# The last token group's feed-forward in two halves, and six result tiles from TensorE products instead of four

**Trace summary.** How to read it: one execution, slowest core, us unless ns; L and a number is a source line. 1 busy time by engine, 2 the same in 40 slices (tenths; PEclk the granted TensorE clock), 3 DMA queues, 4 the chain that set the end, 5 groups by cost and what they waited for, 6 DMA issues and landing times.

```text
span 262.4 us, 5940 instructions; the slowest of 8 cores (258.1 to 262.4 us)
## 1 busy us (share of the span) xinstructions
PE 232.8 (89%) x2240; PEld 162.7 (62%) x2240; DVE 200.1 (76%) x540; ACT 189.6 (72%) x298; POOL 174.9 (67%) x148
## 2 busy tenths in 40 slices
PE   1539897999979999999999999999999999999772
PEld 0427455788846677678776777788789554442230
DVE  3769887959899979878788888777458898999102
ACT  2066761666879788989999898999855686667850
POOL 1154957755069879997989879899967001292892
PEclk9999999999999999999999999999999999999999
DMA  5999999200000000340000700007003300003036
GB/s 130 226 280 271 268 202 174 38 0 2 0 0 2 2 0 5 50 75 0 2 0 7 118 0 2 2 4 121 2 2 61 63 0 0 2 1 120 2 120 240
DMA packets 13678, 17.03 MB, mean 65 GB/s; under 512 B 3441, under 2 KB 12786, under 8 KB 13650
## 3 DMA queue, kind: packets, MB, share of 16 engines
q1 hardware_dynamic: 11392, 13.44, 20.9%
q0 software_dynamic: 2112, 3.15, 7.4%
q10 hardware_dynamic: 146, 0.07, 0.1%
HBM read 10.36 MB, written 3.15 MB: 51 GB/s over the span
## 4 chain that ended last, share of the span: by engine, by line
PE 71%; DVE 13%; DMA 5%; issue 3%; SPq 3%; ACT 2%; POOL 1%; DVEq 0%; ACTq 0%; POOLq 0%
PE ps L627 9%; PE ps L734 8%; PE ps L572 7%; PE ps L657 6%; PE ps L662 6%; PE ps L660 6%; PE ps L664 6%; DMA wide<-in_x 5%; PE ps L611 5%; PE ps L768 3%; PE ps L583 3%; PE ps L759 3%; DVE mxp L1312 2%; PE ps L545 2%; PE ps L602 2%
## 5 line engine op out<-in xcount | busy, mean ns | idle before, releaser
L1651 POOL TENSOR_TENSOR pool<-pool 128x1024 f16<-128x1024 f32 x46 | 100.1, 2202 | 14.7 <-ACT pool L1001 14.4
L1307 DVE TENSOR_REDUCE mxp<-ps 128x1 f32<-128x512 f32 x96 | 64.5, 690 | 11.3 <-PE ps L572 9.4
L1001 ACT ACTIVATE pool<-ps 128x1024 f32<-128x1024 f32 x56 | 56.9, 1030 | 1.7 <-PE ps L627 1.7
L997 ACT ACTIVATE pool<-ps 128x1024 f16<-128x1024 f32 x46 | 47.4, 1029 | 12.9 <-PE ps L627 12.9
L660 PE MATMUL ps<-vs,pool 128*128 128x97 f16 x368 | 52.8, 206 | 0.4 <-DVEq L1236 0.4
L662 PE MATMUL ps<-vs,pool 128*128 128x96 f16 x368 | 52.7, 207 | 0.0
L664 PE MATMUL ps<-vs,pool 128*128 128x97 f16 x368 | 52.6, 206 | 0.0
L1039 ACT ACTIVATE pool<-ps,gelu_scale 128x512 f32<-128x512 f32 x48 | 30.9, 692 | 13.5 <-PE ps L759 13.5
L662 PEld LDWEIGHTS ps<-vs,pool 128*128 128x128 f16 x368 | 35.8, 97 | 6.8
L660 PEld LDWEIGHTS ps<-vs,pool 128*128 128x128 f16 x368 | 35.5, 97 | 5.8 <-issue 0.9
L572 PE MATMUL ps<-ks,qs 96*128 96x512 bf16 x96 | 36.5, 382 | 0.9 <-DVE mxp L1307 0.8
(11 more groups left out here) (181 smaller groups left out, 466.1 us busy)
## 6 DMA issues: line engine op xcount, KB each, us to landing
xtok<-in_xtok SPq DMA_DIRECT2D x7, 768.0 KB, 14.4
xtok<-shift_row POOLq DMA_DIRECT2D x4, 768.0 KB, 6.7
wide<-in_x SPq DMA_DIRECT2D x8, 192.0 KB, 14.0
out<-xtok SPq DMA_DIRECT2D x2, 768.0 KB, 3.8
out<-xtok SPq DMA_DIRECT2D x3, 384.0 KB, 3.1
xtok<-in_xtok SPq DMA_DIRECT2D x4, 192.0 KB, 4.4
wp_raw<-in_w_proj_t SPq DMA_DIRECT2D x1, 576.0 KB, 8.6
fc_raw<-in_fc_t SPq DMA_DIRECT2D x3, 192.0 KB, 9.6
```

The lines of the kernel that those rows point to most:

```text
L997: act.activation(p_hi[:, i % RING, :].rearrange("p (h n) -> p h n", h=KPU), scores, ACT.Exp, scale=SCALE).then_inc(high_act, 1)
L1001: act.activation(p32[:, i % RING, :].rearrange("p (h n) -> p h n", h=KPU), scores, ACT.Exp, scale=SCALE).then_inc(exp_done, 1)
L1307: v.tensor_reduce(mxp[:, t, c:c + 1], ps[:, MAX_BANKS[n % 2], :], AX.X, ALU.max).then_inc(mx_free, 1)
L1651: g.tensor_tensor(p_lo[:, i % RING, :], p32[:, i % RING, :], p_hi[:, i % RING, :], ALU.subtract).then_inc(low_pool, 1)
```

**Timings so far.**

| what | value |
|---|---|
| median of 3 | 262.72 us (262.48 to 263.27) |
| profiled execution | 264.16 us |
| span of its slowest core (core 4) | 262.4 us; the cores 258.1 to 262.4 |
| busy | PE 232.8 (89%), DVE 200.1 (76%), ACT 189.6 (72%), POOL 174.9 (67%) |
| ACT, 128x1024 activation (L1001) | 1030 ns each |
| in group 3: four down products (L768), each in float32, 128x512 | 1.06 us together |
| in group 3: copy of z by ACT (L1046), 128x512 | 0.60 us |
| 232.0 to 244.3 us | PE 10.68, DVE 11.33, ACT 8.68, POOL 6.75 of 12.3 us |
| 244.3 to 254.5 us | PE 8.34, DVE 0.29, ACT 8.29, POOL 10.05 of 10.2 us |
| 254.5 to 262.4 us | PE 2.85, DVE 2.23, ACT 0.00, POOL 3.22 of 7.9 us, DMA 56% |

**Reference program.**

```python
x = x + conv(ln_c(x))                 # attention on 96 of 384 channels, projection, batch norm
t = to_tokens(x)                      # each core: 2048 tokens of 384 channels
w_fc   = kron(c_fc_1, c_fc_2)         # (1536x32) x (1x12)
w_proj = kron(c_proj_1, c_proj_2)     # (32x1536) x (12x1)
t = t + gelu(ln_t(t) @ w_fc.T) @ w_proj.T
```

**Change tried.** Group 3 becomes two parts of two tiles. `PARTS` lists five parts: three whole groups and the two halves. Each half has its own turning of u, twelve up products and GELUs of 256 columns, down products and copy of z, so there are 60 steps where there were 48. VectorE finishes the first half's u ahead of tiles 2 and 3 of the group, and copies the first half's turned u between those two tiles. Tiles 2 and 3 of group 2 are also made by products (L792) and added by VectorE. Four of the six result products are put into the stream, at steps 45, 46, 56 and 57. The turning of z of group 2 moves from step 44 to 50. GpSimd adds 10 tiles instead of 12, with spreading and adding interleaved tile by tile, and still begins group 1 when all of u is split. The order of the stores follows.

```diff
-PRODUCTS_AHEAD = (6, 6, 6, 0)
+PRODUCTS_AHEAD = (6, 6, 6, 0, 0)
...
-DOWN_AFTER, Z_COPY_AFTER, Z_TURN_AT, LAST_TURN_AT = 6, 15, (19, 31, 44), (6, 8, 10)
-RESULT_AT = ()
+DOWN_AFTER, Z_COPY_AFTER, Z_TURN_AT, LAST_TURN_AT = 6, 15, (19, 31, 50), (6, 8, 10)
+RESULT_AT = (45, 46, 56, 57)
...
-RESULTS_POOL = 3
+RESULTS_POOL = NG * TPC - 6
+
+PARTS = tuple((q, 0, TPC) for q in range(NG - 1)) + ((NG - 1, 0, TPC // 2), (NG - 1, TPC // 2, TPC // 2))
+NP = len(PARTS)
...
+def part_columns(p):
+    q, first, count = PARTS[p]
+    return slice(first * P, (first + count) * P)
...
             sp.wait_ge(out_pool, TPC)
             store(0, TPC)
+            sp.wait_ge(out_dve, 2)
+            store(RESULTS_POOL, 2)
+            sp.wait_ge(out_pool, TPC + TPC // 2)
+            store(TPC, TPC // 2)
+            sp.wait_ge(out_dve, 4)
+            store(RESULTS_POOL + 2, 2)
             sp.wait_ge(out_pool, 2 * TPC)
-            store(TPC, TPC)
-            sp.wait_ge(out_dve, 1)
-            store((NG - 1) * TPC, 1)
-            sp.wait_ge(out_pool, 2 * TPC + TPC // 2)
+            store(TPC + TPC // 2, TPC // 2)
+            sp.wait_ge(out_dve, 6)
+            store(RESULTS_POOL + 4, 2)
+            sp.wait_ge(out_pool, RESULTS_POOL)
             store(2 * TPC, TPC // 2)
-            sp.wait_ge(out_dve, 2)
-            store((NG - 1) * TPC + 1, 1)
-            sp.wait_ge(out_dve, TPC)
-            store((NG - 1) * TPC + 2, TPC // 2)
-            sp.wait_ge(out_pool, 3 * TPC)
-            store(2 * TPC + TPC // 2, TPC // 2)
             sp.wait_ge(stored, 16 * 7)
...
-            def turn_u(q):
-
-                pe.wait_ge(u_split, (q + 1) * 4)
-                if q >= 1:
+            def turn_u(p):
+
+                q, first, count = PARTS[p]
+                pe.wait_ge(u_split, (p + 1) * 4)
+                if p >= 1:

                     pe.wait_ge(xt_copied, NG * KT)
-                for t in range(TPC):
+                if p == NP - 1:
+                    pe.wait_ge(ut_copied, p)
+                    pe.wait_ge(zt_copied, 2)
+                for t in range(first, first + count):
                     last = pe.transpose(bank16(u_bank(q), F16)[0:3 * DR, t * P:(t + 1) * P], us[:, q % 2, t, :], ident_h[:, :])
                 last.then_inc(ut_ready, 1)

-            def up(q, j):
-
-                n = q * JT + j
+            def up(p, j):
+
+                n, q, cols = p * JT + j, PARTS[p][0], part_columns(p)
                 if j == 0:
-                    pe.wait_ge(ut_copied, q + 1)
+                    pe.wait_ge(ut_copied, p + 1)
                     pe.wait_ge(wp_ready, 2)
                 if n < len(UP_BANKS):

                     pe.wait_ge(xt_copied, 2 * KT + n + 1)
                 pe.wait_ge(g_ready, n + 1)
-                mm(ps[:, UP_BANKS[n % len(UP_BANKS)], :], fc1[:, j * P:(j + 1) * P], uc[:, q % 2, :], start=True, stop=True
-                   ).then_inc(h_ready, 1)
-
-            def down(q, r):
-
-                pe.wait_ge(g_ready, q * JT + 4 * r + 4 + len(UP_BANKS))
-                if r == 0 and q >= 1:
-                    pe.wait_ge(z_copied, q)
+                mm(ps[:, UP_BANKS[n % len(UP_BANKS)], 0:PARTS[p][2] * P], fc1[:, j * P:(j + 1) * P], uc[:, q % 2, cols],
+                   start=True, stop=True).then_inc(h_ready, 1)
+
+            def down(p, r):
+
+                cols = part_columns(p)
+                pe.wait_ge(g_ready, p * JT + 4 * r + 4 + len(UP_BANKS))
+                if r == 0 and p >= 1:
+                    pe.wait_ge(z_copied, p)
                 for c in range(4):
-                    last = mm(ps[c * DR:(c + 1) * DR, Z_BANK, :], p1t[:, 4 * r + c, :], gel[:, 4 * r + c, :],
+                    last = mm(ps[c * DR:(c + 1) * DR, Z_BANK, cols], p1t[:, 4 * r + c, :], gel[:, 4 * r + c, cols],
                               start=(r == 0), stop=(r == JT // 4 - 1), tile_position=(0, c * DR))
                 last.then_inc(down_done, 1)
...
-                q, t = RESULTS_POOL + n // TPC, n % TPC
-                pe.wait_ge(z_copied, q + 1)
+                q, t = divmod(RESULTS_POOL + n, TPC)
+                pe.wait_ge(z_copied, NG - 1 if q < NG - 1 else NG if t < TPC // 2 else NP)
                 if n == 0:
                     pe.wait_ge(p2_ready, 1)
                 if n < len(TILE_BANKS):
                     pe.wait_ge(x1_ready, NG * TPC + n + 1 - len(TILE_BANKS))
                 else:
                     pe.wait_ge(out_dve, n + 1 - len(TILE_BANKS))
-                mm(ps[:, result_bank(q, t), 0:C], zs[q % 2][:, t * P:(t + 1) * P], p2_parts[:, :], start=True, stop=True
+                mm(ps[:, result_bank(n), 0:C], zs[q % 2][:, t * P:(t + 1) * P], p2_parts[:, :], start=True, stop=True
                    ).then_inc(result_ready, 1)

             def phase_c():
                 products = chain(*(project(q) for q in range(1, NG)))
-                for n in range(NG * JT + DOWN_AFTER + 9 - JT):
-                    q, j = divmod(n, JT)
-                    if j == 0 and q < NG:
-                        turn_u(q)
-                        for _ in range(PRODUCTS_AHEAD[q]):
+                for n in range(NP * JT + DOWN_AFTER + 9 - JT):
+                    p, j = divmod(n, JT)
+                    if j == 0 and p < NP:
+                        turn_u(p)
+                        for _ in range(PRODUCTS_AHEAD[p]):
                             next(products)
-                    if q < NG:
-                        up(q, j)
+                    if p < NP:
+                        up(p, j)
                     if n in LAST_TURN_AT:
                         turn_input(NG - 1, LAST_TURN_AT.index(n), TURN_BANK)
                     if n < len(PRODUCTS_AT):
@@ -810,11 +824,11 @@
                     if n in RESULT_AT:
                         result(RESULT_AT.index(n))
                     done, step = divmod(n - DOWN_AFTER, 4)
-                    if step == 0 and 0 <= done < NG * JT // 4:
+                    if step == 0 and 0 <= done < NP * JT // 4:
                         down(*divmod(done, JT // 4))
                     if n in Z_TURN_AT:
                         turn_z(Z_TURN_AT.index(n))
-                for n in range(len(RESULT_AT), (NG - RESULTS_POOL) * TPC):
+                for n in range(len(RESULT_AT), NG * TPC - RESULTS_POOL):
                     result(n)
-            def gelu(q, j):
-
-                n = q * JT + j
+            def gelu(p, j):
+
+                n, cols = p * JT + j, part_columns(p)
                 act.wait_ge(h_ready, n + 1)
-                if q >= 1 and j % 4 == 0:
-
-                    act.wait_ge(down_done, (q - 1) * (JT // 4) + j // 4 + 1)
-                act.activation(gel[:, j, :], ps[:, UP_BANKS[n % len(UP_BANKS)], :], ACT.Gelu, scale=gelu_scale[:, 0:1]).then_inc(g_ready, 1)
-
-            def copy_z(q):
-
-                act.wait_ge(down_done, (q + 1) * (JT // 4))
-                if q >= 2:
-                    act.wait_ge(zt_ready, q - 1)
-                act.activation(zs[q % 2], ps[:, Z_BANK, :], ACT.Copy).then_inc(z_copied, 1)
+                if 1 <= p < NG and j % 4 == 0:
+
+                    act.wait_ge(down_done, (p - 1) * (JT // 4) + j // 4 + 1)
+                act.activation(gel[:, j, cols], ps[:, UP_BANKS[n % len(UP_BANKS)], 0:PARTS[p][2] * P], ACT.Gelu,
+                               scale=gelu_scale[:, 0:1]).then_inc(g_ready, 1)
+
+            def copy_z(p):
+
+                q, cols = PARTS[p][0], part_columns(p)
+                act.wait_ge(down_done, (p + 1) * (JT // 4))
+                if 2 <= p < NG:
+                    act.wait_ge(zt_ready, p - 1)
+                act.activation(zs[q % 2][:, cols], ps[:, Z_BANK, cols], ACT.Copy).then_inc(z_copied, 1)
...
-                if t >= 1:
+                follows = t not in [first for group, first, count in PARTS if group == q]
+                if follows:
                     tile_moments(q, t - 1)
...
+            def normalise(p):
+
+                q, first, count = PARTS[p]
+                tile_moments(q, first + count - 1)
+                v.wait_ge(c_moments, q * TPC + first + count)
+                v.tensor_scalar(cvar[:, q % 2, first:first + count], cmv[:, q % 2, first:first + count, 1], LN_FFN_EPS, None,
+                                ALU.add).then_inc(c_var, 1)
+                fold_tile(q, first + count - 1)
...
-                for q in range(1, NG):
+                for q in range(1, NG - 1):
                     for t in range(TPC):
                         residual(q, t)
                         if t == 0 and q >= 2:
@@ -1497,10 +1519,20 @@
                     if q >= 2:
                         copy_zt(q - 2)
                     split_u(q)
+                residual(NG - 1, 0)
+                copy_u(NG - 2)
+                residual(NG - 1, 1)
+                normalise(NG - 1)
+                split_u(NG - 1)
+                residual(NG - 1, 2)
                 copy_u(NG - 1)
-                copy_zt(NG - 2)
```

(92 more changed lines are left out.)

**Outcome.** Run time went up by 0.99%.

The changed kernel takes 265.12 us (median of 4, 264.49 to 266.87), the kernel before 262.75: the ratio is 1.0099, interval 1.0061 to 1.0138. It is slower by about 2.6 us by the ratio and 2.4 by the medians. The profiled execution is one of 266.87 us, with a span of 265.1 us on core 1 (cores 260.5 to 265.1).

A forecast was written before the change was run, and what follows sets the result against it. ScalarE's GELUs, then the tail, were taken to set the last operation, with GpSimd as close: +1.1 us there, less 0.6 of queue, 0.5 us slower. Forecast 263.2 us, 8 in 10 between 261.6 and 264.8.

The forecast's parts named there:

- The earlier start: Group 3's first half: operand turned at about 242.8, copied by 243.2, GELUs start near 243.6, 1.1 us sooner.
- The second half's operand: VectorE copies the first half's operand before the last tile, whose 4.9 us then starts at 243.2; operand ready near 248.0.
- The GELU's cost: ScalarE in group 3: 0.39 us per 256-column GELU against 0.61 for 512; twice twelve are 9.4 us instead of 7.3.
- The starving: Four product results and one turn moved into TensorE's stream starve ScalarE some 1.2 us, last GELU over at 255.7.
- The tail: Behind the last GELU: down product 0.5, copy 0.4, two results 1.4, addition 0.6; ends about 258.9, before 258.0.
- The sum: Whole kernel: +1.1 us on the last operation, less 0.6 of queue, 0.5 us slower.
- GpSimd: GpSimd waits for all operands, begins group 1 at 248.0, not 243.4; six tiles take 10.6 us, ending 258.7, before 257.7.
- the prediction's way to a faster time: TensorE absorbs moved products without starving, GpSimd runs quicker, stores end right behind: 261.4 us; faster by over 0.3%: 0.24.
- The queue: Last two stores leave at 259 to 259.6, a 384 KB one lands 3.1 later; less queued data returns 0.6 us.

**Why the prediction was wrong.**

Slower was forecast at 0.38, no more likely than no change within 0.3%, and slower came true; the size, 0.5 us to 263.2, did not: 265.12 us, above the range of 261.6 to 264.8.

**The main cause.** What TensorE, ScalarE and VectorE do one after another, from ScalarE's copy of z of group 1 to VectorE's last addition, takes 2.49 us longer (20.11 to 22.60 us). 1.83 of that is the four result products placed among the GELUs: with them left out, and the halves kept, the stretch was 20.77 us. With only the pair at steps 56 and 57 it was 21.56, so that pair costs 0.8 us and the pair at 45 and 46 another 1.0. The remaining 0.66 us is what halving costs net, after all that it gives back. Behind the last addition 0.4 us were returned (4.4 to 4.0 us), where 1.5 could have been: with the last two stores exchanged the kernel took 264.16 us beside 265.53. That makes 2.1 us on the chain, of the 2.4 to 2.6 measured (the interval of the ratio is 1.6 to 3.6 us).

**The earlier start: right.** The prediction had the first half's GELUs begin 1.1 us sooner, near 243.6. The first of them begins at 244.20, which is 243.6 after the 0.6 us of shift, and the first up product is issued at 243.88, 1.05 us ahead of the 244.33 before.

**The second half's operand: right, and it did not matter.** It was forecast for 248.0, since VectorE copies the first half's operand before it takes the last tile. It came at 248.28 - 0.6 = 247.7. But TensorE took it up at 250.18, 1.9 us after it was ready, since it runs its program in order and had result products to do first. With one pair of products less that delay was 0.85 us.

**The GELU's cost: right in size.** 0.39 us for 256 columns was estimated; 0.40 was measured. The 0.61 for 512 columns was 2.44 / 4 and counts the end of the last GELU; they follow each other at (2.44 - 0.69) / 3 = 0.58. The Trainium skill, page "ScalarE: Activation LUTs", section "Rules for kernel authors", gives about 0.3 us for each activation (with a bias that is a [128,1] operand) and about 0.83 ns for each element. The trace agrees in the slope, (689 - 477) / 256 = 0.83 ns, and gives 477 - 212 = 265 ns for the fixed part of one instruction's duration; at 0.40 us apart, neighbours overlap a little. Doing each GELU of the last group of the kernel before in two instructions cost 1.37 us on the chain, less than the doubled fixed part, as ScalarE had 0.3 us of waiting to fill and such GELUs followed each other at 0.37 us.

**The starving: the step that failed.** The prediction had ScalarE starve for 1.2 us by four result products and a turning of z. ScalarE waited 2.8 us for TensorE among the half-width GELUs: 0.96 by the first pair of result products, 0.28 and 0.31 by the second and 0.70 by the turning of z, 2.25 us for what the 1.2 stood for. Two more waits, 0.29 ahead of the copy of z of group 2 and 0.30 at the second half's turning of u, were not in the forecast. Behind each wait the small overlap of two GELUs is lost as well, so that the four products alone cost 1.83 us. The last GELU ended at 257.74 - 0.6 = 257.1, forecast 255.7, and the last addition at 260.5, forecast 258.9.

The estimate gave the products a cost without looking at how far TensorE can run ahead. The up products rotate over three banks, so it is at most three GELUs ahead: about 1.2 us of half-width GELUs, 1.75 of whole ones. In the changed kernel the two result products at steps 45 and 46 and a down step behind them leave room for a single up product, from 247.94 to 250.06, 2.1 us; the GELU behind them waits 0.96. Halving is not the reason: in the kernel before, group whole, one such pair takes TensorE from 250.14 to 252.74, 2.6 us, and lengthened the chain by 1.28 us, more than either pair does after halving. Nor do TensorE's busy shares tell the two kernels apart: 12.48 us of 14.60 after (243.9 to 258.5 us) and 6.87 of 8.04 before (244.76 to 252.80), 85% in both.

**The tail: right.** From the last GELU to the last addition 3.2 us were forecast and 3.35 measured (5.28 before).

**The sum.** Some of its steps do not add up: 243.6 and 10.4 make 254.0 and not 254.5 (and one of the two copies of z comes after the last GELU), the four terms of the tail make 2.9 and not 3.2, and 258.9 is 0.9 and not 1.1 later than 258.0. Each of these slips makes the forecast later, so it is by luck nearer to the measured time than its own terms are.

**GpSimd: right, and it did not set the end.** Its last addition came at 258.5, forecast 258.7. It was no longer level with VectorE, but 2 us ahead. It did not run quicker beside an idle VectorE, as the prediction's way to a faster time had it: its six tiles took 10.75 us, forecast 10.6. Where GpSimd kept twelve tiles with the halves, it did set the end: its last addition came 24.14 us after the copy of z, and the kernel took 265.67 us.

**The queue: the second miss.** The last two stores were to leave at 259 to 259.6; they left at 261.1 and 261.5, or 260.5 and 260.9 after the shift. The prediction did not follow the order of the waits in the store queue: tiles ready at 259.10 stood behind the wait for VectorE at 261.09, with the DMA engines idle for 2 us. It had 0.6 us returned; 0.4 was.

What was only inferred: that the lead of three banks is what a run of TensorE work has to fit in is read from the rows and the program; no run placed the same products apart, or moved them away from the down step.

**What to carry to other kernels.**

Before work is moved from the tail into a stream of two engines, lay it beside the lead that the feeding engine can have there. Here that was three up products, 1.2 us of half-width GELUs or 1.75 us of whole ones, while two result products with a down step took 2.1 to 2.6 us; each pair cost 0.8 to 1.3 us, with and without halving. A shorter tail is worth only what the chain ahead of it doesn't lose: halving cut the tail by 1.9 us, and the last GELU came 4.4 us later, 2.6 of it by halving and 1.8 by the moved products. Lay in-order stores out by when their tiles are finished in the trace; one exchanged wait was worth 1.2 us here.

**What the runs showed of the hardware.**

On some cores TensorE's granted clock falls from 2.4 to 1.2 GHz in this stretch. In the changed kernel's profiled execution six cores ran the distance in 22.60 to 22.61 us, and cores 6 and 7 in 24.12 and 24.23, with the clock at the lower level for about 3 us. Core 6:

```profile
246.00:248.00 2.00, 1.69 (x19) 1.11 (x11) 0.60 (x2) 1.30 (x5) 2.00 (x4) 1.00 0.00 0
248.00:250.00 2.00, 1.88 (x12) 0.85 (x13) 0.62 (x2) 1.51 (x5) 1.86 (x2) 0.56 0.22 77
250.00:252.00 2.00, 2.00 (x6) 0.95 (x5) 0.56 (x1) 1.14 (x3) 1.99 (x3) 0.58 0.88 316
```

Ahead of the fall it was busy 1.69 us of 2, with half-width products of group 3 and waits of some tenths of a microsecond, and a down step then took 1.08 us, where 0.64 is its time at the full clock. In the kernel before no core was longer in this stretch, but halving is not needed for it: with group 3 whole and each GELU in two instructions, core 5 took 23.19 us where the others took 21.5. By the Trainium skill, page "TensorE: Matmul & The Clock Gate", section "A second HAM failure mode: psum-queue depth-cycling", frequent short idle times between groups of matmuls can make the clock swing between its two levels; the rows agree as far as such short waits stand ahead of the fall, but the six cores at full clock run the same program with the same waits, so why it fell on these two stays open. The slowest core of that execution was at full clock throughout, so this is no part of the 2.49 us. It can be part of a time: in a second profile of the changed kernel, and in that of the kernel with its last two stores exchanged, the one core whose clock fell here was the slowest, by 0.2 and 0.6 us.

Also not expected: a down step of four float32 products of half the columns took 0.64 us and not half of 1.06.
